# Attention loop of a decoder layer: four row groups of scores in four PSUM banks, loop written out, gating by groups of batches, operands laid out on the host

**Profiler page.** One profiled execution on the slowest core, in us unless ns is written; L12 is line 12 of the kernel. 1 busy time (PEld: TensorE's weight loads), 2 busy tenths in 40 slices (PEclk: granted clock), 3 DMA queues, 4 the chain that ended last, 5 costly groups with the idle time before them and its releaser, 6 DMA issues.

```text
span 855.8 us, 21886 instructions
## 1 busy us (share of the span) xinstructions
PE 800.1 (93%) x5716; PEld 582.3 (68%) x5717; DVE 522.3 (61%) x1766; ACT 396.9 (46%) x1208; POOL 313.0 (37%) x451
## 2 busy tenths in 40 slices
PE   6978999999999999999999976699999999999895
PEld 6856788878787878877887762266666666655553
DVE  4633577777777777777777775334444443445995
ACT  2125666666666666666666621133333333330433
POOL 1000222343434343343334345145555555551101
PEclk9988999999999999999999997699999999999998
DMA  8843762232322223232322244352222222225882
GB/s 288 327 145 101 206 210 75 64 86 68 79 70 77 72 75 77 76 75 79 85 63 81 80 160 137 87 171 83 86 86 86 86 85 85 83 75 199 289 297 74
DMA packets 83829, 101.14 MB, mean 118 GB/s; under 512 B 12368, under 2 KB 70736, under 8 KB 83152
## 3 DMA queue, kind: packets, MB, share of 16 engines
q1 hardware_dynamic: 66752, 72.42, 28.5%
q0 software_dynamic: 6816, 18.92, 6.2%
q10 hardware_dynamic: 10224, 9.35, 4.2%
HBM read 59.97 MB, written 40.67 MB: 118 GB/s over the span
## 4 chain that ended last, share of the span: by engine, by line
PE 66%; issue 13%; DVE 9%; DMA 4%; POOL 2%; ACT 2%; SPq 2%; DVEq 0%; POOLq 0%; ACTq 0%
PE ps L1006 15%; PE ps L1017 7%; PE ps L801 5%; PE ps L814 5%; PE ps L920 4%; PE ps L830 4%; PE ps L972 4%; PE ps L777 3%; PE ps L780 3%; PE ps L923 3%; PE ps L794 3%; PE ps L992 2%; PE ps L999 2%; DMA xT_dram<-pT 2%; DVE nmax L1292 2%
## 5 line engine op out<-in xcount | busy, mean ns | idle before, releaser
L1104 ACT ACTIVATE prob<-ps,nmax 128x128 f32<-128x128 f32 x512 | 150.0, 402 | 16.8 <-DVE nmax L1292 16.8
L1113 ACT COPY pT<-ps 128x512 f32<-128x512 f32 x128 | 78.0, 610 | 146.3 <-PE ps L814 146.2
L1006 PE MATMUL ps<-first_use,xgT 128*128 x284 | 137.3, 607 | 1.4 <-ACT xgT L1210 1.4
L1472 DVE TENSOR_TENSOR hid<-ps,attn_only 128x512 f32<-128x512 f32 x71 | 49.1, 692 | 95.3 <-PE ps L1006 94.2
L1292 DVE TENSOR_REDUCE nmax<-ps 128x4 f32<-128x512 f32 x128 | 82.4, 686 | 39.7 <-PE ps L801 39.7
L639 POOL TENSOR_TENSOR rot<-products 128x128 f32<-128x128 f32 x128 | 55.4, 453 | 134.0 <-DVE products L1421 77.2
L1210 ACT COPY xgT<-ps 128x256 f32<-128x256 f32 x71 | 26.4, 373 | 135.5 <-PE ps L992 135.5
L693 POOL TENSOR_TENSOR gate_h<-hid,sil 128x256 f32<-128x256 f32 x71 | 50.8, 715 | 101.3 <-DVE result_row L1482 82.5
L814 PE MATMUL ps<-tf,prob 128*128 128x128 f32 x512 | 82.4, 284 | 2.1 <-ACT pT L1113 1.9
L1006 PEld LDWEIGHTS ps<-first_use,xgT 128*128 128x128 f32 x284 | 54.7, 194 | 41.0 <-issue 37.5
L801 PEld LDWEIGHTS ps<-attn_only 32*128 32x128 f32 x1024 | 62.9, 188 | 27.0 <-issue 27.0
(11 more groups left out here) (135 smaller groups left out, 1538.2 us busy)
## 6 DMA issues: line engine op xcount, KB each, us to landing
xg<-sent ACTq DMA_DIRECT2D x68, 128.5 KB, 2.1
first_use<-back SPq DMA_DIRECT2D x8, 1024.0 KB, 8.2
first_use<-in_x SPq DMA_DIRECT2D x8, 512.0 KB, 7.7
xT_dram<-pT SPq DMA_DIRECT2D x4, 1024.0 KB, 5.8
k_dram<-first_use SPq DMA_DIRECT2D x4, 1024.0 KB, 4.7
attn_only<-xT_dram SPq DMA_DIRECT2D x32, 128.0 KB, 2.0
attn_only<-k_dram SPq DMA_DIRECT2D x256, 16.0 KB
cn<-in_ctx SPq DMA_DIRECT2D x32, 128.0 KB, 2.9
```

The costliest lines, as they stand in the source:

```text
L1006: mm = eng.matmul(ps[:, r, :], xgT[:, r, c, :], rw1_sb[:, bass.ds(e * (DC * 2 * FFN) + c * 2 * FFN, 2 * FFN)], start=(c == 0), stop=(c == ...
L1104: ins = eng.activation(prob[:, r, 4 * u + n, :], SCORE[u % 2][:, n * P:(n + 1) * P], ACT.Exp, bias=nmax[:, r, 4 * u + n:4 * u + n + 1])
L1113: eng.copy(pT[:, u, :, :].rearrange("p n t -> p (n t)"), PROBT).then_inc(pT_set, 1)
```

**Timings so far.**

| What | Value |
|---|---|
| Time, median of 3 | 855.4 us (852.94 to 857.7) |
| The profiled execution's own time | 857.65 us, span 855.8 us |
| Busy share of the span: TensorE, its weight loads, VectorE, ScalarE, GpSimd | 93%, 68%, 61%, 46%, 37% |
| 120 to 340 us (attention loop): busy in 220 us, TensorE, VectorE, ScalarE, GpSimd | 217.24, 165.47, 139.69, 84.13 us |
| Mean DMA rate | 118 GB/s |

**Task.**

```python
# _L0_attn_ref (H = 16, Dh = 16)
qkv = einsum('bsd,de->bse', x, qkv_weights).reshape(-1, 3 * D)
# q, k, v: (B*H, S, Dh) by plain reshapes of the three thirds
a = einsum('aib,ajb->aij', q, k) / sqrt(Dh)
a = softmax(tril * a + NEG_INF * (1.0 - tril))
heads = einsum('aij,ajb->aib', a, v)
# _L0_xattn_ref
qh = _xpos(q @ Wq); kh = _xpos(k @ Wk, inverse_scale=True); vh = v @ Wv
return (einsum('bld,bmd->blm', qh, kh) * decay_mask) @ vh
# _L0_ffn_ref
shared_out = swiglu(x @ sw1 + sb1) @ sw2 + sb2
probs = softmax(x @ gate_w + gate_b); topk_probs, topk_idx = top_k(probs, 2)
routed_out = sum over the two experts of topk_probs * (swiglu(x @ rw1[e] + rb1[e]) @ rw2[e] + rb2[e])
return shared_out + routed_out
# the layer
x = layernorm(x + attn(x)); x = layernorm(x + xattn(x, ctx, ctx)); x = layernorm(x + ffn(x))
```

**Change tried.** The loop is written out as steps n = -2 to 40 without a register. Scores of all four row groups are issued in turn into four banks (0 to 3); the masks of the next batch are laid during this one, each when the exponentials of its bank are done. The other products share banks 4 to 7: q, v, the turned query, the second scores and their product with v in bank 6, the turned key, x1, x2, gate logits and places in bank 7. The stages lie further apart: the second projections are those of n-3, the second scores of n-4, gate logits of n-5. Gating (softmax of the logits, top two, places) runs once per group of four batches (the last four in two groups of two), and scatters follow by a group. The scattered row carries its row number and both experts in three extra columns, so that one copy serves both sends; the expert stage works out which of the two a row is by one more VectorE operation per tile. The host gives x turned, x in the blocks that the k projection takes, the context turned, and the query and key weights with even and odd columns apart, so the transposes and copies of the first stage and of the context go.

```diff
+        SCORE = [ps[:, u, :] for u in range(4)]
+        PROBT = ps[:, 4, :]
+        HEADS_T = ps[:, 5, :].rearrange("p (x t) -> p x t", t=P)
+        QV = ps[:, 6, :]
+        Q_TURNED = ps[:, 6, 0:D].rearrange("p (r t) -> p r t", t=P)
         SCX = ps[:, 6, 0:P]
+        YX = ps[:, 6, 0:D]
+        K_TURNED = ps[:, 7, 0:D].rearrange("p (r t) -> p r t", t=P)
+        XV = ps[:, 7, D:2 * D]
+        TR = ps[:, 7, 0:D]
...
+MAX_ORDER = (3, 0, 2, 1)
+        def expd_count(t, u):
+            return 4 * t + MAX_ORDER.index(u) + 1
...
         @block.tensor
-            turn_group(0)
             for g in range(NG):
-                if g + 1 < NG:
-                    turn_group(g + 1)
                 project_k(g)
...
+            def lay_mask(t, u):
+                after(eng, expd, expd_count(t - 1, u))
+                eng.matmul(SCORE[u].rearrange("p (h j) -> p h j", j=P), ident_bf,
+                           causal_bf.unsqueeze(1).broadcast_to([P, 4, P]), start=True, stop=False,
+                           skip_group_check=True)
+            def scores(t):
+                eng.wait_ge(q_set, t + 1)
+                eng.wait_ge(kp_in[t % 2], t // 2 * 128 + 128)
                 for c in range(2):
                     for e in range(2):
                         n = 2 * c + e
-                        for u in both:
+                        for u in range(4):
+                            mm = eng.matmul(SCORE[u][:, n * P:(n + 1) * P].rearrange("p (d u) -> p d u", u=NU),
+                                            qT[32 * u:32 * u + 32, t % 2, c, :],
+                                            kp[32 * u:32 * u + 32, t % 2, e, c * DH:(c + 1) * DH, :],
                                             start=False, stop=(n == 3), skip_group_check=True)
...
+            # step(n) on TensorE, in order (each with its waits):
+            # scores(n); turn_probs(n-1, 0); heads back (n-2); xq (n-3); turn_probs(n-1, 1);
+            # xk and xv (n-3); turn_probs(n-1, 2); second scores (n-4); lay_mask(n+1, 0);
+            # weigh(n-1, 0); turn_probs(n-1, 3); YX (n-4);
+                t = n - 5
+                if live(t):
+                    eng.wait_ge(x2_set, t + 1)
...
+                    for c in range(DC):
+                        mm = eng.transpose(TR[:, c * P:(c + 1) * P], packets[:, t % SLOTS, c * P:(c + 1) * P], ident)
+                    mm.then_inc(x2_turned, 1)
+                shared_first(n)
+                if live(n + 1):
+                    lay_mask(n + 1, 2)
+                    lay_mask(n + 1, 3)
+                if live(n - 1):
+                    weigh(n - 1, 2)
+                if live(n + 1):
+                    project(n + 1)
+                t = n - 5
+                if live(t):
+                    eng.wait_ge(x2T_set, t + 1)
+                    for c in range(DC):
+                        mm = eng.matmul(GATE, x2T[:, t % 2, c, :], gate_w_sb[:, c, :], start=(c == 0), stop=(c == DC - 1))
+                    mm.then_inc(gate_made, 1)
+                if live(n + 1):
+                    lay_mask(n + 1, 1)
+            # places of a group (every fourth step); transposes of x1 (n-2)
...
         @block.scalar
+            # step(n) on ScalarE, in order: out_probs(n-1, 0); exps(n, 3); out_probs(n-1, 1); exps(n, 0);
+            # xv (n-3); out_probs(n-1, 2); out_probs(n-1, 3);
+                t = n - 5
+                if live(t):
+                    eng.wait_ge(x2_turned, t + 1)
...
+                    eng.copy(x2T[:, t % 2, :, :].rearrange("p c t -> p (c t)"), TR).then_inc(x2T_set, 1)
+                if live(n):
+                    exps(n, 2)
+            # oT (n-1)
+                t = n + 1
+                if live(t):
+                    eng.wait_ge(qv_made, t + 1)
+                    after(eng, scored, (t - 1) * 4)
+                    eng.mul(qT[:, t % 2, :, :].rearrange("p c t -> p (c t)"), QV[:, 0:D], 1.0 / np.sqrt(DH)).then_inc(q_set, 1)
+                if live(n):
+                    exps(n, 1)
+            # va (n+1); x1T (n-2)
...
+GROUPS = [(lo, 4) for lo in range(0, B - 4, 4)] + [(B - 4, 2), (B - 2, 2)]
+def group_step(q):
+    return GROUPS[q][0] + GROUPS[q][1] + 5
...
+    rows = arrays["x"]
+    arrays["x_turned"] = np.ascontiguousarray(rows.reshape(B, S, DC, P).transpose(0, 3, 2, 1))
+    arrays["x_blocks"] = np.ascontiguousarray(rows.reshape(NG, GB, NU, DH, DC, P).transpose(0, 5, 2, 4, 1, 3)
+                                              ).reshape(NG, P, NU, DC * GB * DH)
+    arrays["ctx_1024"] = np.ascontiguousarray(arrays["ctx_1024"].reshape(B, S, DC, P).transpose(0, 3, 2, 1))
+    for name in ("L0_xattn_Wq", "L0_xattn_Wk"):
+        arrays[name] = np.ascontiguousarray(arrays[name].reshape(D, D // 2, 2).transpose(0, 2, 1)).reshape(D, D)
```

More of the change, by code:

```diff
@@ L67, in shape_tables, with group_of, groups_at, sent_at @@
     return np.ascontiguousarray(f32, np.float32), np.ascontiguousarray(bf, np.float32)
[L70 to L77, removed]
+def group_of(t):
+    return min(t // 4, len(GROUPS) - 2) + (t >= B - 2)
+def group_step(q):
+    return GROUPS[q][0] + GROUPS[q][1] + 5
+def groups_at(n, lag):
+    return [q for q in range(len(GROUPS)) if group_step(q) + lag == n]
+def sent_at(n):
+    return [lo + j for q, (lo, size) in enumerate(GROUPS) for j in range(size)
+            if group_step(q) + 3 + (j if size == 4 else 0) == n]
+def decoder_kernel(nc, x, ctx_turned, wqkv, xwq, xwk, xwv, gate_w, gate_b, sw1, sb1, sw2, sb2,
+                   rw1, rb1, rw2, rb2, table_f32, table_bf16, x_turned, x_blocks, out):
     ctx = ExitStack()
@@ L270, in decoder_kernel @@
         consts_set = sem("consts_set")
[L271 to L274, removed]
+        first_in = [sem(f"first_in{j}") for j in range(4)]
+        xTu_in = [sem(f"xTu_in{g}") for g in range(NG)]
+        wk_in = sem("wk_in")
+        cT_in = [sem("cT_in0"), sem("cT_in1")]
         k_made = sem("k_made")
-        xTn_set = sem("xTn_set")
-        cT_set = sem("cT_set")
-        xTu_set = sem("xTu_set")
         kk_set = sem("kk_set")
-        xT_stored = sem("xT_stored")
-        k_stored = sem("k_stored")
+        k_stored = [sem("k_stored_first"), sem("k_stored_rest")]
         xT_in = [sem("xT_in0"), sem("xT_in1")]
@@ L347, in decoder_kernel @@
         pos_set = sem("pos_set")
-        sent_in = [sem("sent_in0"), sem("sent_in1")]
+        sent_in = [sem(f"sent_in{i}") for i in range(SLOTS)]
         zeros_sent = sem("zeros_sent")
@@ L385, in decoder_kernel, with live @@
         block = ctx.enter_context(nc.Block())
[L386 to L401, removed]
+        FIRST_STEP, END_STEP = -2, group_step(len(GROUPS) - 1) + 4
+        def live(t):
+            return 0 <= t < B
+        def expd_count(t, u):
+            return 4 * t + MAX_ORDER.index(u) + 1
         def after(eng, what, count):
@@ L410, in kk_of @@
             return first_use[:, g * GB * D:(g + 1) * GB * D]
-        def rows_done(count):
-            return min(count, B) if isinstance(count, int) else count
         @block.sync
         def _(eng):
[L418 to L424, removed]
+            wqkv_rows = wqkv.rearrange("(c p) n -> p c n", p=P)
+            eng.dma_start(wqkv_sb[:, :, D:2 * D], wqkv_rows[:, :, D:2 * D]).then_inc(wk_in, 16)
+            for j in range(4):
+                eng.dma_start(xTu[0][:, 2 * j:2 * j + 2, :, :, :].rearrange("p u c b i -> p (u c b i)"),
+                              x_blocks[0, :, 2 * j:2 * j + 2].rearrange("p u n -> p (u n)")).then_inc(first_in[j], 16)
+            for g in range(1, NG):
+                eng.dma_start(xTu[g][:, :, :, :, :].rearrange("p u c b i -> p (u c b i)"),
+                              x_blocks[g].rearrange("p u n -> p (u n)")).then_inc(xTu_in[g], 16)
             eng.dma_start(ident, table_f32[:, 0:P]).then_inc(ident_in, 16)
-            load_x(0)
-            eng.dma_start(wqkv_sb[:, :, :], wqkv.rearrange("(c p) n -> p c n", p=P)).then_inc(w_in, 16)
-            load_x(1)
+            for n in (0, 2):
+                eng.dma_start(wqkv_sb[:, :, n * D:(n + 1) * D], wqkv_rows[:, :, n * D:(n + 1) * D]).then_inc(w_in, 16)
             def load_small():
@@ L443, in store_k @@
                 eng.dma_start(k_dram[g * GB:(g + 1) * GB].rearrange("b i g f -> (b i) (g f)"),
[L444 to L461, removed]
+                              kk_of(g)).then_inc(k_stored[min(g, 1)], 16)
+            load_small()
+            for g in range(NG - 1):
+                store_k(g)
+            eng.wait_ge(k_stored[0], 16)
             def load_rb_h(first, end):
@@ L509, in step @@
                                       rw2[e].rearrange("(c p) n -> p c n", p=P)).then_inc(ffn_in, 16)
[L510 to L517, removed]
+                t = n - 2
+                if live(t):
+                    after(eng, xkv_made, t - 1)
+                    eng.dma_start(cT[:, t % 2, :, :], ctx_turned[t]).then_inc(cT_in[t % 2], 16)
+                t = n - 1
+                if live(t):
```

(273 more changed lines are left out.)

631 lines of the change are left out of this document (192 added, 439 removed).

**Predicted.** TensorE was taken to bound the kernel, at 13.90 us a batch. Steps of 15.4 us add 40 us over 27 batches, the front gives back 13, the end costs about 4: 884 us, range 856 to 906.

**Outcome.** Change in run time: +3.8%.

The changed kernel takes 887.63 us (median of 10 runs, 880.01 to 891.61) against 853.44 us of the kernel before beside it: ratio 1.0385, 95% interval 1.0353 to 1.0418. The time fell in the predicted range of 856 to 906 us.

The account below looks back on a forecast made before the run.

Parts of the forecast that it names:

- The two waits: Each batch, TensorE idles for ScalarE before the masks of row group 2 (about 1.7 us) and group 1 (about 1.4 us).
- TensorE's own work: Attention loop: TensorE's work per batch falls from 13.90 us to an estimated 12.3 us.
- The savings that it names: TensorE, per batch: scores on four row groups about 1.0 us, context transposes gone 0.2, contiguous second-projection weights 0.2 to 0.3.
- The step: One batch of the attention loop: 12.3 + 1.7 + 1.4 = 15.4 us, 1.5 us more than before.
- +40, -13 and +4: Whole kernel, in us: 27 batches with all stages running +40, front -13, three more short steps at the end +4.
- Front and end: Start: turning of x goes, about 13 us back; end: three more short steps cost about 4 us.
- the 11.1 us priced for the turning: Start of the kernel: turning x keeps TensorE busy 11.1 us, beside stores and copies of x; it goes.
- The drain of the pipeline: End of the attention loop: three more, short steps cost about 4 us.
- The other side of the bet: Waits vanish as row groups and ScalarE overlap: 1.6 us less in 32 batches, 13 at front, 800 us; faster 0.2.

**Why the prediction was right.**

**The main cause.** The change made TensorE's work per batch shorter and the batch longer, because TensorE then waits twice per step for ScalarE's exponentials: 1.51 us ahead of the mask of row group 2, behind ScalarE's copy of x2T, and 1.17 us ahead of the mask of group 1, behind its copy of q. With only the order of these items changed, the same work took 804.26 us instead of 887.63: moving the two masks behind the projection gave 824.26, putting the exponentials ahead of the copy of q gave 849.17, and both together left TensorE without a wait at the masks in the steady loop and 12.38 us a step, against 14.95 in the change and 13.89 before it.

**The two waits.** The prediction read them from the order of instructions in the diff, with durations of the kernel before: an x2T copy (0.39) and four exponentials (1.20) with nothing for TensorE to do beside them, 1.7 us; a copy of q (0.46) and four exponentials (1.20) less the gate logits, 1.4 us. Measured: 1.51 and 1.17. Both were put 0.2 too high. About half of that lies in the sums: 0.39 + 1.20 is 1.59, not 1.7, and 0.46 + 1.20 - 0.4 is 1.26, not 1.4, and nothing in the prediction says what the rest is for.

**TensorE's own work.** Put at 12.3 us a step, 1.6 less than before. With both waits taken away the step is 12.38 us, so the size was right. (The savings that it names, 1.0, 0.2 and 0.2 to 0.3, add up to 1.4 to 1.5 and not to 1.6; measured are 1.51.) The scores alone fell from 2 x 1.09 to 1.10 us, as put ("about 1.0 us less"), but only half by what the prediction named. With the two reorderings and the scores issued two row groups at a time, still into four banks, the 32 records took 1.65 us and the kernel 821.13 us: four row groups in turn are worth 0.55 us, and the other 0.53 us goes with one burst of scores in a step instead of two. The remaining 0.43 us, put to the turned context and to contiguous weights, were not taken apart by any run.

**The step.** 15.4 us were put, 14.95 measured: +1.06 us a step and not +1.5, so the steady loop cost 27.5 us in 26 steps where 40 were put for 27. The prediction's terms, +40, -13 and +4, make 31 us; on its 855.4 us that is 886, and it said 884.

**The first steps.** The prediction gave no cost to the steps in which not all stages run; from the scores of batch 0 to those of batch 5 the change lost 6.9 us. There TensorE stood 15.6 us ahead of the mask between 38 and 103 us (total, times, longest), where the kernel before waited 2.6 us for exponentials between 40 and 110 us:

```profile
PE ps L751 <- ACT prob L1067: 15.6, 10, 3.1
```

With both reorderings this stretch took 58.9 us against 72.8 in the change, so the order of these items counts here too. TensorE's granted clock differs as well: over this stretch, between its two levels of 1.2 and 2.4 GHz, it averaged 0.86 of the upper one in the change (TensorE busy 51.5 of 72.8 us), 0.90 before it (59.5 of 65.9) and 0.91 with both reorderings (46.6 of 58.9). How much of the 6.9 us is the clock was not separated.

**Front and end.** 13 us were to come back at the start and 9.4 did. Turning x went, but the first projection of k could begin only when its block of x had landed, at 6.43 us (the turning began at 5.14), and the first of the four groups of projections took 9.94 us where each of the others took 7.07. Its first twelve products took 634 ns each, the later ones 379, which the mean of the first line shows (after, 0 to 41 us: busy, mean ns, idle before):

```profile
L716 PE MATMUL ps<-attn_only,prob 128*128 128x256 f32 x64 | 16.8, 432 | 6.4 <-DMA prob<-in_x_blocks 6.4
L716 PE MATMUL ps<-attn_only,first_use 128*128 128x256 f32 x64 | 14.0, 379 | 0.0
```

In the kernel before, a slow start fell to the turning: its first 32 records took 421 ns each, its last 32 took 273. So part of the 11.1 us priced for the turning belonged to the start, and a slow start stayed. The rows give the granted clock as 1.00 in both, and the cause is not shown.

The drain of the pipeline was put 4 us longer and was 6.0. In it GpSimd issues the last 18 scatters nearly back to back, of about 1 us each, and the chain of the last work runs through the last twelve of them; TensorE stood 14.2 us for the first packets of the expert stage, against 5.5 before. That grouping the batches causes this was not tried.

```profile
L643 POOL DMA_INDIRECT sent<-packets,pos x18: 956/960/1527, 545.7 to 569.1; - x18
```

(The scatters from 545 to 575 us: duration in ns, least, median and most; first and last start.)

So the total came within 4 us of the 884 predicted partly because errors met: the steady steps were put some 12 us too high, the front's gain 3.6 us too high, the first steps and the drain together some 9 us too low. That much of the closeness is luck. The mechanism, the two waits, and its sign were right.

**The other side of the bet.** It was 800 us if the waits vanished (1.6 us in each of 32 batches and 13 at the front are 64 us, which on 855.4 gives 791 and not 800). They did not vanish, but with the two reorderings, which take them from the steady loop, the kernel took 804.26 us. The price of the order is thus about 83 us, 887.63 less 804.26: some 67 in the steady steps (388.74 to 321.97), 14 in the first ones, the rest in smaller pieces.

**Latency, not throughput.** The Trainium skill, "TensorEngine Tiling (Array Packing)", section PSUM Bottleneck, warns that tiling speeds up TensorE but not the reading out of PSUM, and that the copy may become the bottleneck after it. The trace agrees only in part: ScalarE was the one waited for, but it was busy 129.86 of 220 us, and a change of order alone took the waits away. What cost the time was the place of its items in the order, not their sum.

**What to carry to other kernels.**

When a change makes the busiest engine's work shorter, walk its queue item by item against the queue that feeds it. Where an item waits for a result that the other engine makes only after consuming the busy engine's previous item, and no other work stands between, the round trip is idle time in every step, whatever the busy shares say (here 1.51 and 1.17 us). Price it by durations from the old trace, and look for independent work (here a product and a projection) to put between the two, or swap the items of the feeding engine; moving two masks and one group of exponentials was worth 9% of the time here (887.63 to 804.26 us).

**What the runs showed of the hardware.**

In these runs the matmuls on 32-row groups cost by the burst as well as by the record. Sixteen records on two row groups, between matmuls on the whole array, took 1.09 us; 32 on two row groups at a time, in one burst, 1.65 us; 32 on four groups in turn, 1.10 us. If a burst has one fixed part, it is an estimated 0.53 us (2 x 1.09 - 1.65), and a record then takes 35 ns with two groups ((1.65 - 0.53) / 32) and 18 ns with four ((1.10 - 0.53) / 32). So by this estimate merging two bursts gave as much as going from two to four groups. In the kernel before, the loads of the score weights began after idle time that the profile puts down to no other engine, about 0.4 us each, twice in a step (the waits of the weight loads from 114 to 478 us):

```profile
PEld ps L801 <- issue: 22.5, 53, 0.4
```

With one burst in a step the same idle time was about 0.2 us, once in a step, with four groups in turn as with two. What TensorE does just ahead of the burst differs too (masks in the kernel before, the transposes of x1 in the others), so these rows alone do not say what the idle time is.

The Trainium skill's "TensorEngine Tiling (Array Packing)", section Key Properties, says that a change of tiling mode drains TensorE, and that different tiles can run in parallel; both fit these numbers, though no run here took the drain by itself.
